# Channel attention with tap rows spread on chip, all key taps on TensorE, key norms as a row of scales, and values split over two engines

**Profile.** The page is one execution under the profiler, slowest core; times in us unless marked ns, Lnnn a source line. Parts: engine busy times, 40 slices in busy tenths (PEclk is TensorE's granted clock), DMA queues, the critical chain, the costliest instruction groups (busy, mean ns, idle before and its releaser), DMA issues.

```text
span 148.8 us, 3451 instructions; the slowest of 8 cores (144.3 to 148.8 us)
## 1 busy us (share of the span) xinstructions
PE 133.8 (90%) x1400; PEld 99.2 (67%) x1400; DVE 94.5 (63%) x279; ACT 73.3 (49%) x154; POOL 45.5 (31%) x71
## 2 busy tenths in 40 slices
PE   6859997977858599999999999999899899999992
PEld 2314453657755297656559999996564657999991
DVE  6439994447474749995455758648888426776522
ACT  3031256456614174656777426484493656552630
POOL 8692003055000500000024577812000020487650
PEclk9999999997799959999999999999999999999998
DMA  5899999700000000000000000000000000000100
GB/s 131 192 260 258 200 187 242 200 13 2 4 4 4 4 2 0 0 0 4 0 0 4 0 0 2 7 0 0 0 0 0 4 0 4 0 0 0 31 0 26
DMA packets 2403, 6.65 MB, mean 45 GB/s; under 512 B 1074, under 2 KB 1298, under 8 KB 2260
## 3 DMA queue, kind: packets, MB, share of 16 engines
q1 hardware_dynamic: 2276, 6.32, 18.3%
q10 hardware_dynamic: 112, 0.12, 0.3%
HBM read 6.24 MB, written 0.20 MB: 43 GB/s over the span
## 4 chain that ended last, share of the span: by engine, by line
PE 62%; DVE 19%; DMA 6%; ACT 4%; issue 4%; POOL 2%; SPq 1%; DVEq 0%; POOLq 0%; ACTq 0%
PE ps L1054 13%; PE ps L1044 12%; DMA fold<-in_fold 6%; DVE ca_qk L507 5%; PE ps L637 5%; DVE tr_max L1358 4%; PE ps L905 4%; PE ps L198 3%; PE ps L990 2%; PE ps L970 2%; PE ps L974 2%; DVE tr_stack L1350 2%; ACT tr_high L1203 2%; PE ps L937 2%; PE ps L887 1%
## 5 line engine op out<-in xcount | busy, mean ns | idle before, releaser
L1251 ACT ACTIVATE tr_hidden<-ps,in 128x256 f32<-128x256 f32 x48 | 19.1, 475 | 18.0 <-PE ps L1044 18.0
L1054 PE MATMUL ps<-in,tr_hidden 128*128 128x96 f32 x192 | 23.2, 273 | 0.0
L1054 PEld LDWEIGHTS ps<-in,tr_hidden 128*128 128x128 f32 x192 | 22.5, 192 | 0.0
L845 POOL TENSOR_SCALAR tr_var<-tr_mv 128x2 f32<-128x2 f32 x8 | 1.9, 234 | 65.4 <-DVE tr_mv L1323 65.4
L198 PE MATMUL ps<-zeros 128*128 128x512 bf16 x63 | 18.8, 412 | 1.2 <-DVE zeros L448 1.2
L1225 ACT ACTIVATE tr_pT<-ps 128x1024 f32<-128x1024 f32 (+2 forms) x12 | 10.9, 917 | 7.9 <-PE ps L974 7.9
L1044 PE MATMUL ps<-tr_x_high,w_high 96*128 96x256 f32 x48 | 14.6, 305 | 0.0
L1044 PE MATMUL ps<-tr_x_low,w_high 96*128 96x256 f32 x48 | 13.8, 287 | 0.0
L1358 DVE TENSOR_REDUCE tr_max<-ps 128x4 f32<-128x1024 f32 (+2 forms) x12 | 12.7, 1083 | 1.4 <-PE ps L941 1.3
L1044 PE MATMUL ps<-tr_x_high,w_low 96*128 96x256 f32 x48 | 13.5, 281 | 0.0
L1452 DVE SCALAR_TENSOR_TENSOR tok<-ps,tr_gates,tok 128x96 f32<-128x96 f32 x32 | 8.7, 309 | 5.1 <-PE ps L1054 4.3
(11 more groups left out here) (194 smaller groups left out, 266.5 us busy)
## 6 DMA issues: line engine op xcount, KB each, us to landing
in<-in_in SPq DMA_DIRECT2D x2, 774.0 KB, 15.5
windows<-in_windows SPq DMA_DIRECT2D x8, 168.0 KB, 11.3
w<-in_w SPq DMA_DIRECT2D x2, 576.0 KB, 13.6
in<-in_in SPq DMA_DIRECT2D x2, 327.8 KB
fold<-in_fold SPq DMA_DIRECT2D x1, 648.0 KB, 8.8
const<-in_const SPq DMA_DIRECT2D x1, 257.0 KB, 9.3
x<-in_x SPq DMA_DIRECT2D x1, 192.0 KB, 3.2
out<-tok SPq DMA_DIRECT2D x2, 96.0 KB, 1.9
```

The lines of the kernel that those rows point to most:

```text
L1054: ins = nc.tensor.matmul(ps[:, RES[e % 2], C * t:C * (t + 1)], hid[:, e % 2, c, P * t:P * (t + 1)], m.layers[l].w2[:, HC * e + c, :], star ...
L1251: nc.scalar.activation(hid[:, e % 2, c, :], hidden_slot(step), ACT.Gelu, bias=m.layers[l].b1[:, step:step + 1]).then_inc(s_h[u], 1)
```

**Starting point.**

- median of 3 runs: 149.97 us (148.38 to 151.41)
- the profiled execution's own time: 150.6 us
- its span on the slowest core (core 6): 148.8 us
- spans of the other cores: 144.3 to 147.0 us
- busy in the span: PE, DVE, ACT, POOL: 133.8, 94.5, 73.3, 45.5 us
- stage of the change, to the end of L547: 31.0 us
- busy from 12.50 to 21.00 us: PE, DVE, ACT, POOL: 8.50, 8.18, 1.69, 0.00 us
- busy share of the DMA engines, 10.4 to 26.8 us: about 1.0

**Reference program.**

```python
qkv = jnp.einsum('bchw,oc->bohw', x, w_qkv)
qkv = lax.conv_general_dilated(qkv, w_dw, window_strides=(1, 1), padding='SAME',
                               feature_group_count=3 * c, ...)      # 3x3 depthwise, nine taps
q, k, v = jnp.split(qkv, 3, axis=1)      # each reshaped to (b, 8 heads, 12, 256)
q = _l2norm(q)                           # t / max(norm over the 256 pixels, 1e-12)
k = _l2norm(k)
scores = jnp.einsum('bhdn,bhen->bhde', q, k) * temperature
attn = jax.nn.softmax(scores, axis=-1)
out = jnp.einsum('bhde,bhen->bhdn', attn, v).reshape(b, c, h, w)
out = jnp.einsum('bchw,oc->bohw', out, w_proj)
```

**Change tried.**

- The tile `fold` and its transfer go. The key and value weights come with `first` (now 155 KB, from 115.1 KB), the projection with `const`, and the tap rows as one row of 1,728 numbers on one partition. Four products with a row of ones (K = 1) spread them over the partitions in PSUM; DVE folds from there in four pieces, placed among the steps of the group norm.
- Keys: all nine taps are folded and summed on PE. DVE adds no key taps. The keys are turned unscaled, raw scores are formed, ACT keeps them, and DVE multiplies them by a row of key scales that PE makes from the diagonal and a matrix of ones; the mask of heads is added on DVE in the instruction that finds the maximum, and no longer by PE.
- Values: image 0 has its nine taps on PE; image 1 is one product, with its centre tap on ACT and eight taps on DVE, placed in four pairs between the later steps.
- Squares of the queries are summed on DVE, of the keys on ACT; POOL makes the two sets of norms one after the other. The scaling of the next layer's query weights goes from DVE to POOL, ahead of the norms, and `qk_low` (L530) moves into the convolution's stage.
- Four products of zeros ahead of the softmax's product (WARM[3]) are not issued any more.

```diff
-K_FOLDED = 6
-FOLD = {"kv": 2 * C, "taps": (K_FOLDED + len(TAPS)) * C, "proj": C}
...
-FIRST = {"groups": C, "qk": 2 * C, "qktaps": 18, "temp": 1}
+V_HALF = 4
+
+
+FIRST = {"groups": C, "q": C, "kv": 2 * C, "qtaps": 9, "vtaps": 9, "temp": 1}
+
+CA_PRODUCTS = ["k_rows_0", "k_rows_1", "means", "variances", "v_rows_0", "v_rows_1", "q", "v_1", "k", "pwT", "q_turned",
+               "k_turned", "proj", "scores", "k_scales", "v_0", "attnproj_0", "attnproj_1", "pointwise_0", "pointwise_1"]
...
+            sp.dma_start(rows[:, :], a["tap_rows"]).then_inc(s_rows, 16)
             sp.dma_start(m.spread[:, :], a["spread"]).then_inc(s_spread, 16)
-            sp.dma_start(m.fold[:, :], a["fold"]).then_inc(s_folds, 16)
             sp.dma_start(m.const[:, :], a["const"]).then_inc(s_const, 16)
...
-            pool.wait_ge(s_ss, 2 * U)
-            pool.tensor_scalar(rn[:, :, :], ss[:, :, :], 1e-24, 1e-24, ALU.max, ALU.max).then_inc(s_rn, 1)
-            pool.wait_ge(s_rn, 1)
-            pool.tensor_tensor(rn[:, :, :], rn[:, :, :], m.power[0:C, 0:2 * U].rearrange("c (t b) -> c t b", t=2),
-                               ALU.pow).then_inc(s_rn, 1)
+            first = m.layers[0]
+            halves = first.qk[:, 0, :, :].rearrange("c k (g o) -> c (k g) o", g=2)
+            pool.wait_ge(m.s_att[0], 48)
+            link(pool.memset(minus[:, :], -1.0))
+            link(pool.tensor_tensor(first.scale, first.scale, minus[:, :], ALU.pow))
+            link(pool.tensor_scalar(first.scale, first.scale, float(C) ** -0.5, 0.0, ALU.mult, ALU.add))
+            pool.tensor_tensor(halves, halves, first.scale.to_broadcast([C + 1, H, HALF]), ALU.mult).then_inc(m.s_scaled, 1)
+
+            def norms(t, squared, done):
+
+                pool.wait_ge(squared, U)
+                link(pool.tensor_scalar(rn[:, t, :], ss[:, t, :], 1e-24, 1e-24, ALU.max, ALU.max))
+                pool.tensor_tensor(rn[:, t, :], rn[:, t, :], m.power[0:C, 0:U], ALU.pow).then_inc(done, 1)
+
+            norms(0, s_ssq, s_rnq)
+            norms(1, s_ssk, s_rnk)
...
+            def spread_rows(t, h):
+
+                k0, k1 = half_taps(h)
+                nc.tensor.matmul(row_part(t, h), ones[0:1, :], rows[:, (len(TAPS) * t + k0) * C:(len(TAPS) * t + k1) * C],
+                                 start=True, stop=True).then_inc(s_pe, 1)
...
             keep_warm(nc, m, 7, WARM[0])
+            pe.wait_ge(s_ones, 1)
+            pe.wait_ge(s_rows, 16)
+            spread_rows(0, 0)
+            spread_rows(0, 1)
             gn_means()
             keep_warm(nc, m, 7, WARM[1])
             gn_variances()
+            spread_rows(1, 0)
+            spread_rows(1, 1)
             keep_warm(nc, m, 7, WARM[2])
...
+            queries()
+            pe.wait_ge(s_taps, 2)
+            folded_taps(0, 6, 0, len(TAPS)).then_inc(s_pe, 1)
 
             pe.wait_ge(s_fold, 1)
             pe.wait_ge(s_const, 16)
-            nc.tensor.transpose(ps[0:C, 7, 0:P], pwf[:, :], m.ident).then_inc(s_pwT, 1)
-            pe.wait_ge(s_taps, 2)
-            folded_taps(2, K_FOLDED, list(range(V_FIRST)), False)
+            nc.tensor.transpose(ps[0:C, 7, 0:P], pwf[:, :], m.ident).then_inc(s_pe, 1)
+            pe.wait_ge(s_masks, 1)
+            pe.wait_ge(s_tap, 8)
+            turn(qk[:, 0], 3).then_inc(s_pe, 1)
+            folded_taps(1, 2, 0, 1, slice(0, 1))
+            pe.wait_ge(s_kk, 1)
+            turn(qk[:, 1], 4).then_inc(s_pe, 1)
             pe.wait_ge(s_pwTk, 1)
-            nc.tensor.matmul(ps[0:C, 7, P:2 * P], m.w_proj, pwT[:, :], start=True, stop=True).then_inc(s_wp, 1)
-
-            pe.wait_ge(s_tap[0], 8)
+            nc.tensor.matmul(ps[0:C, 7, P:2 * P], m.w_proj, pwT[:, :], start=True, stop=True).then_inc(s_pe, 1)
+            folded_taps(1, 2, 1, 2, slice(0, 1))
+            pe.wait_ge(s_qTk, 1)
+            pe.wait_ge(s_kTk, 1)
             for b in range(U):
                 for t in range(TPI):
-                    ins = nc.tensor.transpose(ps[:, 3, C * (TPI * b + t):C * (TPI * b + t + 1)], qk[:, 0, b, P * t:P * (t + 1)],
-                                              m.ident[0:C, 0:C])
-            ins.then_inc(s_qT, 1)
-            folded_taps(2, K_FOLDED, list(range(V_FIRST, V_SECOND)), False)
-            for b in range(U):
-                pe.wait_ge(s_kn, b + 1)
-                for t in range(TPI):
-                    ins = nc.tensor.matmul(ps[:, KT_BANK[b], C * t:C * (t + 1)], qk[:, 1, b, P * t:P * (t + 1)], kd[:, b, :],
-                                           start=True, stop=True)
-                ins.then_inc(s_kT, 1)
-            folded_taps(2, K_FOLDED, list(range(V_SECOND, len(TAPS))), True).then_inc(s_v, 1)
-            pe.wait_ge(s_masks, 1)
-            pe.wait_ge(s_qTk, 1)
-            pe.wait_ge(s_kTk, U)
-            for b in range(U):
-                out = ps[0:C, 5, C * b:C * (b + 1)]
-                for t in range(TPI):
-                    nc.tensor.matmul(out, qT[:, TPI * b + t, :], kT[:, TPI * b + t, :], start=(t == 0), stop=False)
-                ins = nc.tensor.matmul(out, m.ident_b[0:C, 0:C], m.heads_b, start=False, stop=True)
-            ins.then_inc(s_sc, 1)
+                    ins = nc.tensor.matmul(ps[0:C, 5, C * b:C * (b + 1)], qT[:, TPI * b + t, :], kT[:, TPI * b + t, :],
+                                           start=(t == 0), stop=(t == TPI - 1))
+            ins.then_inc(s_pe, 1)
             pe.wait_ge(s_wpk, 1)
-            for b in range(U):
-                nc.tensor.matmul(ps[:, PW_BANK[b], 0:N], pwT[:, :], m.x[:, b, :], start=True, stop=False)
-            keep_warm(nc, m, 3, WARM[3])
-            pe.wait_ge(s_vk, 1)
+            nc.tensor.matmul(ps[:, PW_BANK[1], 0:N], pwT[:, :], m.x[:, 1, :], start=True, stop=False)
+            pe.wait_ge(s_kd, U)
+            nc.tensor.matmul(ps[0:C, 0, 0:U * C], ones[:, :], kd[:, :, :].rearrange("c b k -> c (b k)"),
+                             start=True, stop=True).then_inc(s_pe, 1)
+            nc.tensor.matmul(ps[:, PW_BANK[0], 0:N], pwT[:, :], m.x[:, 0, :], start=True, stop=False)
+            folded_taps(1, 2, 2, len(TAPS), slice(0, 1)).then_inc(s_pe, 1)
             for b in range(U):
                 pe.wait_ge(s_at, b + 1)
                 nc.tensor.matmul(ps[0:C, AP_BANK[b], 0:P], at[:, b, :], wpf[:, :],
-                                 start=True, stop=True).then_inc(s_ap, 1)
+                                 start=True, stop=True).then_inc(s_pe, 1)
             for b in range(U):
+                if b:
+                    pe.wait_ge(s_vtap, len(TAPS) - 1)
+                else:
+                    pe.wait_ge(s_vk, 1)
                 pe.wait_ge(s_apk[b], 1)
-                nc.tensor.matmul(ps[:, PW_BANK[b], 0:N], apk[:, b, :], vk[:, b, :], start=False, stop=True).then_inc(s_pw, 1)
+                nc.tensor.matmul(ps[:, PW_BANK[b], 0:N], apk[:, b, :], vk[:, b, :], start=False, stop=True).then_inc(s_pe, 1)
...
+            act.wait_ge(s_pe, PE["v_1"])
+            nc.scalar.activation(vk[:, 1, :], ps[0:C, 1, 0:N], ACT.Copy, scale=m.d_v[:, 4:5]).then_inc(s_vctr, 1)
...
-            act.wait_ge(s_kp, 1)
-            nc.scalar.copy(qk[:, 1, :, :].rearrange("c b n -> c (b n)"), ps[0:C, 6, :]).then_inc(s_ctr, 1)
-
-            def squares(t):
-                act.wait_ge(s_tap[t], 8 if t == 0 else len(TAPS) - K_FOLDED)
-                for b in range(U):
-                    nc.scalar.activation(sq[:, U * t + b, :], qk[:, t, b, :], ACT.Square,
-                                         accum_out=ss[:, t, b:b + 1]).then_inc(s_ss, 1)
-
-            act.wait_ge(s_pwT, 1)
-            nc.scalar.copy(pwT[:, :], ps[0:C, 7, 0:P]).then_inc(s_pwTk, 1)
-            squares(0)
-            squares(1)
-            act.wait_ge(s_qT, 1)
-            nc.scalar.copy(qT[:, :, :].rearrange("p k c -> p (k c)"), ps[:, 3, 0:U * TPI * C]).then_inc(s_qTk, 1)
+            nc.scalar.copy(m.masks[:, :], m.const[:, 0:3 * P]).then_inc(s_masks, 1)
             first = m.layers[0]
+            act.wait_ge(m.s_w1[0], 16)
+            nc.scalar.copy(first.w1_high[:, :], first.w1[:, :]).then_inc(m.s_high, 1)
             act.wait_ge(m.s_scaled, 1)
             nc.scalar.copy(first.qk_high[:, :, :, :], first.qk).then_inc(m.s_high, 1)
-            act.wait_ge(m.s_w1[0], 16)
-            nc.scalar.copy(first.w1_high[:, :], first.w1[:, :]).then_inc(m.s_high, 1)
-            act.wait_ge(s_kT, 1)
-            nc.scalar.copy(kT[:, 0:TPI, :].rearrange("p k c -> p (k c)"), ps[:, KT_BANK[0], 0:TPI * C]).then_inc(s_kTk, 1)
-            act.wait_ge(s_v, 1)
-            nc.scalar.copy(vk[:, :, :].rearrange("c b n -> c (b n)"), ps[0:C, 2, :]).then_inc(s_vk, 1)
+            act.wait_ge(s_pe, PE["k"])
+            nc.scalar.copy(qk[:, 1, :, :].rearrange("c b n -> c (b n)"), ps[0:C, 6, :]).then_inc(s_kk, 1)
+            for b in range(U):
+                act.wait_ge(s_kk, 1)
+                nc.scalar.activation(sq[:, U + b, :], qk[:, 1, b, :], ACT.Square, accum_out=ss[:, 1, b:b + 1]).then_inc(s_ssk, 1)
```

(196 more changed lines are left out.)

55 lines of the change are left out of this document (14 added, 41 removed).

**After the run.** Run time went up by 2.0%.

The changed kernel takes 152.09 us, the median of 4 runs (151.45 to 153.06), against 149.4 us for the kernel before (148.38 to 151.41): ratio 1.0201, 95% interval 1.0155 to 1.0248. It is slower by about 2%, where 148.0 us was forecast; the interval lies wholly above 1 and on both sides of 1.02.

The account below looks back on a forecast made before the run. One path through the first 31.0 us of the 148.8 us span was taken as the bound; a late start and new links offset savings, the stage ending at 29.1, later work 1.9 us earlier: 148.0 us, range 146.0 to 150.0.

Parts of the forecast that it names:

- The start of the query product: Group norm's stretch on PE: with two folds and the other spreads among its steps, query product at 9.9 us, not 8.30.
- the first two spreads: On PE before the means: products of 384 and 480 columns cost some 1.4 us; means begin near 6.3, not 5.12.
- The way to the other side: K=1 products at half speed delay group norm 3 us; stage ends near 32.5, kernel 151.5 us; slower by over 2%: 0.07.
- Its second half: Softmax stretch on DVE: value taps each stand ahead of a softmax step, part of the route to 151.5 us.
- The part behind the query product: From the query product at 9.9 us to the stage's end at 29.1 us, instead of 31.0.
- The key taps moved to TensorE: Behind queries and values on PE: nine key taps at 0.8 us each, 7.1 us, until 18.4.
- the scores: After the keys are kept, turned and kept again: scores at about 21.3 us against 25.83, 4.5 us early.
- the key taps on VectorE: Removed from DVE's path: 5 of 15 instructions, about 2.3 of 8.44 us.
- The transfer: Start of the path: the fold transfer, which set the end until 10.4 us, is removed from it.

**Why the prediction was wrong.**

The main cause: the four products that spread the tap rows contract over a single row, and on five of eight cores TensorE ran at its 1.2 GHz level through and behind them, where the kernel before was at 2.4 GHz from about 5 us on seven of eight cores. With the same products made 97 rows high, same columns and same place, the kernel took 147.27 us, ratio 0.9873 (0.9838 to 0.9908), against 1.0201 (1.0155 to 1.0248) for the change as made. The pair of records of the query product took 1.02 us on all eight cores with 97 rows; in the three kernels with one-row spreads (the change as made, with a memset of GpSimd put off, and with five products of zeros out too) it took 1.69 to 2.02 us on every core.

- **The start of the query product, forecast at 9.9 us.** This step failed. The prediction priced the first two spreads at 1.4 us from a 512-column pair at full clock, and let everything ahead of the queries run at that clock. On five of eight cores the first two took 3.19 us, the second two 3.19 again, the products of zeros between them and the queries 2.31 us instead of 1.24, and the query product began at 14.8 us. On the other three the clock rose once, fell in the second spreads, and it began at about 12.3. With 97 rows it began at 9.5 to 10.9 us: the forecast time was about right for products that keep the clock, and the clock was what it left out of the likeliest case. The price was also a little low by its own row: 864 columns at 0.98 us for 512 are 1.65 us, and the 97-row products took 1.66 at full clock. The Trainium skill, TensorE: Matmul & The Clock Gate, Part 1: The HAM clock gate, says that the array's default is the half rate and that activity releases it. The trace agrees: 512-column products of zeros took about 0.42 us each at the start of the kernel, and 0.25 us each or less once the clock was up. These runs add that products one row high, back to back for 3 us, neither raised the clock on five cores nor kept it on three.
- **The way to the other side.** The prediction named it: the one-row products run at half speed, the stage ends near 32.5 us and the kernel takes 151.5 us. But it took half speed for the price of those products alone, and gave all outcomes slower by over 2% a chance of 0.07. Products of 96 and 128 rows behind them ran at half speed too: the query pair took 1.91 us and not 1.02. Its second half, VectorE's value taps each ahead of a softmax step, is not what made the loss: the stage ended 3.0 us later on the latest core (35.0 us against 31.9), while the part behind the query product became shorter.
- **The part behind the query product.** It was forecast at 19.2 us (9.9 to 29.1), where the kernel before needed 23.7 on the core that waited longest for the fold transfer and 20.5 on the one that waited least. It took 20.1 in the changed kernel, of which the slow query and value products explain 1.2, and 18.9 with the 97-row spreads. The key taps moved to TensorE took 7.26 us (forecast 7.1). With the tap rows brought from memory again and the rest kept, the kernel took 148.85 us, ratio 0.9865 (0.9807 to 0.9923). With 97 rows the scores began 11.0 us behind the query product (forecast 11.4). So this part came out as forecast once the clock was up. One count in it was off: the key taps on VectorE were 3 of its 15 instructions and not 5, and without them it needed 6.33 us instead of 8.44, 2.1 less where 2.3 was forecast.
- **VectorE held up by GpSimd.** The prediction had not seen that the later group norm would bring the normalisation of an image under GpSimd's memset, where it took 2.55 us instead of 0.42. The Trainium skill, SBUF — State Buffer, SBUF: two separate sides, says that the two engines share a pair of ports as a lock: GpSimd and certain VectorE instructions hold it for the whole instruction, whichever starts first, and the other is blocked. The trace agrees on the lock, since the instruction ends 0.14 us after the 2.34 us memset; that the first holds it the trace does not show, as VectorE's record begins 0.07 us before the memset's (11.88 and 11.95). It was no cause of the loss: with the memset put off, VectorE took 0.41 us, the query product still began at 14.82 us behind the products of zeros, and the kernel took 152.08 us, ratio 1.0203. With the five zeros left out too, the query product began 1.8 us earlier on one of the cores that end last, and the key taps there took 9.08 us instead of 7.26: 152.2 us.
- **The transfer.** The prediction took it off the path, where it stood until 10.4 us on the profiled core, and between about 7.9 and 11.35 us on the eight. Its removal was worth less than that suggests: with it back and the rest kept, the stage ended at 28.0 to 29.2 us, and with 97-row spreads at 28.3 to 29.8, so the spreads, at their best, only drew level.

**What to carry to other kernels.**

A broadcast by a product of one row by many columns is not only its own time: ahead of real work it can leave TensorE at half clock for what stands right behind it, here until about 17 us. Give such a product full height with rows of zeros (one memset here), and before moving work into a warm-up stretch ask what keeps the clock up there. When two suspects overlap in time, remove each alone: the 2.1 us that VectorE lost to GpSimd's memset looked like half the damage, and winning them back alone was worth nothing.

**What the runs showed of the hardware.**

- The height of the products decided the clock of what followed: behind spreads one row high (3.19 us for the four records) five 512-column products of zeros took 2.31 us, behind the same columns 97 rows high (1.67 us) they took 1.25 us, on all eight cores. Height was not the only condition: with no spreads at all, four of eight cores took 2.23 to 2.29 us for the five.
- At full clock one row cost what 97 rows cost: on the core where the clock was up soonest, the first two one-row spreads took 1.69 us, against 1.66 us.
- The granted clock in the profile read 1.00 from 4.7 to 14.8 us on a core where 512 bfloat16 columns took 0.42 us each and the clock had not risen before. On a core where it had risen and fallen, it read 0.50 from 9.6 to 14.8 us for the same durations. Ahead of the first rise the level is read from durations; the same columns take 0.25 us each or less at full clock (five in 1.25 us).
- A VectorE instruction of 256 elements from and to on-chip memory took 2.55 us while GpSimd's memset of 2.34 us ran, and 0.41 us without it. A fold of 480 columns that read the tap rows from PSUM took 0.65 us beside the memset and 0.65 us without it.
